# Pairs of steps in a linear recurrence, norms by one scan, residuals on VectorE, and new orders on every engine

## The diff under test

The recurrence is taken in pairs of steps. For 256 pairs, in two groups of 128, the state of every odd token is found by a scan with powers of A squared (7 and 8 levels); its input is A B x of the even token plus B x of the odd one. The output of an even token is then C A times the state of the pair before plus (C B + I) x. The products A B, C B + I and C A are three new matmuls. Tokens are stored even and odd, and the host puts the output in order.

The residuals of stage 1 are added on VectorE; those of stages 0 and 3 and of the odd tiles of stage 2 stay matmuls on TensorE, and those of the even tiles of stage 2 lie in C B + I. The 21 norms come from one matmul, one root, one more matmul and one scan instruction on VectorE. The small spectral results lie in the bank of the contexts. The values are computed at the start, where matmuls on zeros stood, and five such matmuls stand among the score tiles (four before). `scale_w` moves from ScalarE to GpSimd, several dequantisations move to the end, and all orders are new.

```diff
+VARIANCE, DEVIATION, RESULT = 1, 2, 3
+RESIDUAL_ON_PE = tuple((a, b) for a in (2, 3) for b in range(BLK))
 NORMS = 2 * POWER_ITERS + 1
 GAIN = 12.0
 DEQUANT = 1.0 / 127.0
-LEVELS = (7, 8, 9, 9)
-POWERS = max(LEVELS) - 1
+LEVELS = (7, 8)
+POWERS = max(LEVELS)
+GROUPS = len(LEVELS)
 PAD = P // 2
...
-WARM_START, WARM_FOLD, WARM_HIGH, WARM_MID = 5, 1, 2, 1
-WARM_TILES = (12, 14, 16, 18)
+WARM_START, WARM_FOLD = 6, 1
+WARM_TILES = (18, 20, 22, 24, 31)
...
+        def tokens(x, i):
+
+            first = i // 2 * 2 * P + i % 2
+            return x[:, first:first + 2 * P - 1:2]
+
+        def in_bank(stage, i):
+
+            return stage == 0 or (stage, i) in RESIDUAL_ON_PE
+
+        def residuals_added(stage, i):
+
+            return sum(not in_bank(stage, tile) for tile in range(i + 1))
...
-            def roots(third):
-                cols = slice(NORMS // 3 * third, NORMS // 3 * (third + 1))
-                nc.gpsimd.tensor_tensor(nrm[:, cols], nsq[:, cols], halves[:, cols], ALU.pow)._wait_ge(s_spr, 6).then_inc(s_po, 1)
+            def roots():
+                nc.gpsimd.tensor_tensor(nrm[:, :], nsq[:, :], halves[0:3 * NORMS, :], ALU.pow)._wait_ge(s_spr, 6).then_inc(s_po, 1)
+
+            def pick_roots():
+                pool.wait_ge(s_picks, 2)
+                nc.gpsimd.tensor_scalar(picked_nrm[:, :], pick[:, :], nrm[:, 0:1], None, ALU.mult)._wait_ge(s_po, 1).then_inc(s_po, 1)
 
             def gains():
                 pool.wait_ge(s_se, 2)
-                nc.gpsimd.tensor_tensor(root_gain[:, :], gain[:, :], halves[:, 0:1], ALU.pow)._wait_ge(s_const, 8).then_inc(s_gain, 1)
+                nc.gpsimd.tensor_tensor(root_gain[:, :], gain[:, :], halves[0:3, :], ALU.pow)._wait_ge(s_const, 4).then_inc(s_gain, 1)
                 nc.gpsimd.tensor_scalar(eps_scaled[:, :], root_gain[:, :], EPS_NORM, None, ALU.mult)._wait_ge(s_gain, 1).then_inc(s_gain, 1)
 
-            def scale(k):
-                if k == 0:
-                    pool.wait_ge(s_gain, 2)
-                before = ones[0:3, 0:1] if k == 0 else scales[:, k - 1:k]
-                nc.gpsimd.tensor_scalar(scales[:, k:k + 1], before, eps_scaled[:, :], nrm[:, k:k + 1],
-                                        ALU.mult, ALU.add)._wait_ge(s_po, k + 3).then_inc(s_po, 1)
-
             def sigma(step):
 
                 if step == 0:
-                    nc.gpsimd.tensor_tensor(sig[:, 0:1], scales[:, NORMS - 2:NORMS - 1], scales[:, NORMS - 1:NORMS],
-                                            ALU.mult)._wait_ge(s_po, NORMS + 3).then_inc(s_sig, 1)
+                    nc.gpsimd.tensor_scalar(sig[:, 1:2], sig[:, 0:1], sig[:, 0:1], root_gain[:, :], ALU.mult, ALU.mult)._wait_ge(s_sig, 1).then_inc(s_sig, 1)
                 elif step == 1:
-
-                    nc.gpsimd.tensor_scalar(sig[:, 2:3], sig[:, 0:1], sig[:, 1:2], root_gain[:, :], ALU.mult, ALU.mult)._wait_ge(s_sig, 2).then_inc(s_sig, 1)
+                    pool.wait_ge(s_spr, 7)
+                    nc.gpsimd.tensor_scalar(sig[:, 2:3], scales[:, NORMS - 2:NORMS - 1], scales[:, NORMS - 1:NORMS], sig[:, 1:2],
+                                            ALU.mult, ALU.mult)._wait_ge(s_sig, 2).then_inc(s_sig, 1)
                 else:
                     nc.gpsimd.tensor_scalar(dsig[:, :], ident[0:3, 0:3], sig[:, 2:3], None, ALU.mult)._wait_ge(s_sig, 3).then_inc(s_sig, 1)
+
+            def scale_w(to):
+
+                src, m = ((0, 0), (3, 0), (4, 1), (5, 2), (1, 1))[to]
+                nc.gpsimd.tensor_scalar(wn[:, to, :], wabc[:, src, :], rsig[:, m:m + 1], None, ALU.mult)._wait_ge(s_spr, 8).then_inc(s_wn, 1)
...
+            def bias(i):
+
+                if i == 0:
+                    pool.wait_ge(s_late, 16 * LATE)
+                nc.gpsimd.tensor_tensor(x_b[:, i, :], xn[:, 0, i, :], b2[:, :], ALU.add)._wait_ge(s_norm[0][i], RESULT).then_inc(s_xb, 1)
...
-            mask(1, 0); hi(2, 1); lo(2, 1); mask(1, 1); mask(1, 3); roots(0); mask(1, 2); scale(0); hi(3, 0);
-            lo(3, 0); scale(1); scale(2); scale(3); scale(4); scale(5); scale(6); mask(2, 0); scale(7);
-            scale(8); scale(9); mask(2, 1); mask(2, 3); scale(10); mask(2, 2); scale(11); scale(12); scale(13);
-            scale(14); scale(15); scale(16); scale(17); scale(18); scale(19); scale(20); sigma(0); sigma(1);
-            sigma(2)
...
+            hi(0, 0); lo(0, 0); lo(0, 1); hi(1, 0); lo(1, 0); odd_products(); even_products(); mask(0, 0);
+            roots(); lo(1, 1); mask(0, 1); pick_roots(); mask(0, 3); gains(); hi(2, 0); lo(2, 0); sigma(0);
+            sigma(1); mask(0, 2); sigma(2); dequant(1); scale_w(0); lo(2, 1); mask(1, 0); mask(1, 1);
+            scale_w(1); scale_w(2); mask(1, 3); mask(1, 2); lo(3, 0); scale_w(3); scale_w(4); dequant(7);
+            mask(2, 0); dequant(8); mask(2, 1); mask(2, 3); hi(3, 1); mask(2, 2); root(0, 0); root(0, 1); bias(0);
+            root(0, 2); root(0, 3); bias(1); bias(2); dequant(5); dequant(2); bias(3); root(1, 0); root(1, 1);
+            dequant(4); dequant(6); dequant(0); dequant(3); root(1, 2); root(1, 3); root(2, 0); root(2, 1);
+            root(2, 2); root(2, 3); root(3, 0); root(3, 1); root(3, 2); root(3, 3)
...
-            exp(37); exp(38); copy_spectral(7); exp(39); scale_w(0); scale_w(1); scale_w(2); scale_w(3)
-            gelu_table(); copy_power(0); copy_ctx_back(0)
-            copy_ctx_back(1); gelu(0); gelu(1); copy_low(0); gelu(2); copy_low(1); gelu(3); copy_low(2)
-            copy_power(4); copy_t(1, 0); copy_low(3); copy_power(5); copy_input(0); copy_t(1, 1); copy_power(6)
-            copy_input(1); copy_t(1, 2); copy_power(7); copy_t(1, 3); copy_input(2); copy_input(3); silu_table()
-            copy_t(2, 0); silu(0); copy_t(2, 1); silu(1); copy_t(2, 2); silu(2); copy_t(2, 3); silu(3)
...
+            exp(34); exp(35); exp(36); exp(37); exp(38); exp(39); copy_power(0); gelu_table();
+            copy_ctx_back(1); copy_power(1); copy_t(0, 0); copy_power(2); gelu(0); gelu(1); copy_low(0);
+            gelu(2); copy_low(1); gelu(3); copy_low(2); copy_low(3); copy_t(1, 1); copy_power(4);
+            copy_power(5); copy_t(1, 2); copy_input(1); copy_power(6); copy_power(7); silu_table();
+            copy_t(2, 0); copy_t(2, 1); silu(0); silu(1); copy_t(2, 2); silu(2); silu(3)
...
+            def inverse_root():
+                v.reciprocal(sig[:, 0:1], misc[0:3, NORMS - 1:NORMS])._wait_ge(s_spf, 7).then_inc(s_sig, 1)
+
+            def norms():
+                dve.wait_ge(s_gain, 2)
+                v.tensor_tensor_scan(scales[:, :], eps_scaled[:, 0:1].to_broadcast([3, NORMS]), misc[0:3, 0:NORMS], 1.0,
+                                     ALU.mult, ALU.add)._wait_ge(s_spf, 7).then_inc(s_spr, 1)
...
+            def add_residual(stage, i):
+
+                if stage == 1:
+                    dve.wait_ge(s_xb, 1 + sum((1, tile) not in RESIDUAL_ON_PE for tile in range(i)))
+                before = x_b[:, i, :] if stage == 1 else xn[:, stage - 1, i, :]
+                v.tensor_tensor(z[:, stage - 1, i, :], BRANCH[stage][i][:, 0:P], before, ALU.add)._wait_ge(s_y[stage], i + 1).then_inc(s_z[stage - 1], 1)
+
...
-                v.tensor_tensor(state(k + 1, q), STATE[q][:, 0:P], state(k, q), ALU.add)._wait_ge(s_level[q], k + 1).then_inc(s_state[q], 1)
...
+            def add(k, g):
+
+                v.tensor_tensor(state(min(k + 1, LEVELS[0]), g), STATE[g][:, 0:P], state(k, g), ALU.add)._wait_ge(s_level[g], k + 1).then_inc(s_state[g], 1)
...
+            copy_ctx_back(0); moments(0, 0); aggr(0, 0); moments(0, 1); aggr(0, 1); norm(0, 0); norm(0, 1);
+            moments(0, 2); moments(0, 3); aggr(0, 2); copy_t(0, 1); aggr(0, 3); norm(0, 2); norm(0, 3);
+            copy_t(0, 2); copy_t(0, 3); add_residual(1, 0); copy_power(3); moments(1, 0); aggr(1, 0);
+            add_residual(1, 1); moments(1, 1); aggr(1, 1); norm(1, 0); norm(1, 1); add_residual(1, 2);
+            copy_t(1, 0); moments(1, 2); add_residual(1, 3); aggr(1, 2); moments(1, 3); copy_input(0); aggr(1, 3);
+            norm(1, 2); add(0, 0); norm(1, 3); add(1, 0); copy_t(1, 3); add(2, 0); add(3, 0); add(0, 1); add(4, 0);
+            add(1, 1); add(5, 0); add(2, 1); add(6, 0); add(3, 1); moments(2, 0); aggr(2, 0); moments(2, 1);
+            add(4, 1); aggr(2, 1); norm(2, 0); add(5, 1); norm(2, 1); add(6, 1); add(7, 1); moments(2, 2);
+            aggr(2, 2); moments(2, 3); aggr(2, 3); norm(2, 2); norm(2, 3); product(0); product(1); moments(3, 0);
+            aggr(3, 0); copy_t(2, 3); moments(3, 1); aggr(3, 1); product(2); norm(3, 1); product(3); norm(3, 0);
+            moments(3, 2); aggr(3, 2); moments(3, 3); aggr(3, 3); norm(3, 2); norm(3, 3)
...
+            def value(i):
+                return mm(bank_ctx[:, i * P:(i + 1) * P], xT[:, i * P:(i + 1) * P], wkv[:, P:2 * P], start=True, stop=True)
...
-            keep_warm(bank_s1[:, 2, :], WARM_HIGH)
+            value(0); value(1)
             pe.wait_ge(s_hi, 2)
             select(1, 0, 0); select(1, 0, 1)
```

(157 more changed lines are left out.)

280 lines of the change are left out of this document (128 added, 152 removed).

## The program it belongs to

```python
x = layernorm(x + attention(x))          # 16 heads of 8, causal, low-rank keys and values
x = layernorm(x + ffn(x))                # gelu(x U1 V1 + b1) U2 V2 + b2, rank 32
x = layernorm(x + recurrence(x))
x = layernorm(x + swiglu(x))             # integer weights times 1/127, 384 hidden

def _spectral_normalize(W):              # for W_A, W_B and W_C
    u = ones / sqrt(128)
    for _ in range(10):                  # power iteration
        v = W.T @ u; v = v / (norm(v) + 1e-12)
        u = W @ v;   u = u / (norm(u) + 1e-12)
    v = W.T @ u; v = v / (norm(v) + 1e-12)
    return W / (u @ (W @ v))

def recurrence(x):                       # A, Bw, C are the normalised matrices
    xb = x @ Bw.T
    h_t = h_(t-1) @ A.T + xb_t           # over 512 steps
    return h @ C.T
```

## Baseline

| what | value |
|---|---|
| median of 3 runs | 99.76 us (99.56 to 99.91) |
| the profiled execution's own time | 99.67 us |
| its span, slowest core | 98.1 us (cores 97.3 to 98.1) |
| TensorE busy | 91.1 us, 93% of the span |
| VectorE, ScalarE, GpSimd busy | 66.9, 52.6 and 44.8 us |
| share of TensorE in the chain that ended last | 65% |
| share of GpSimd in it | 17%, of which the scales (L468) 7% |

### Its profile

How to read it: one execution, slowest core, us unless ns; L and a number is a source line. 1 busy time by engine, 2 the same in 40 slices (tenths; PEclk the granted TensorE clock), 3 DMA queues, 4 the chain that set the end, 5 groups by cost and what they waited for, 6 DMA issues and landing times.

```text
span 98.1 us, 2414 instructions; the slowest of 8 cores (97.3 to 98.1 us)
## 1 busy us (share of the span) xinstructions
PE 91.1 (93%) x806; PEld 61.0 (62%) x807; DVE 66.9 (68%) x201; ACT 52.6 (54%) x124; POOL 44.8 (46%) x106
## 2 busy tenths in 40 slices
PE   4999899999999999999989799999999999999950
PEld 1343346466768244435245258888789999999940
DVE  3878789998739849999313224994437799766661
ACT  3147763482548737968969488137866710323300
POOL 6504991012986809998897700440242002232240
PEclk9999999999999669999999999999999999999998
DMA  2451665162000000000210000000000000000001
GB/s 9 144 173 47 116 95 75 12 168 79 2 3 8 0 2 4 1 8 0 57 33 0 0 0 0 7 0 0 0 0 0 7 3 0 0 0 7 27 27 53
DMA packets 2787, 2.86 MB, mean 29 GB/s; under 512 B 856, under 2 KB 2232, under 8 KB 2776
## 3 DMA queue, kind: packets, MB, share of 16 engines
q1 hardware_dynamic: 2344, 2.06, 9.5%
q0 software_dynamic: 288, 0.40, 2.1%
q10 hardware_dynamic: 144, 0.26, 0.7%
HBM read 1.64 MB, written 0.26 MB: 19 GB/s over the span
## 4 chain that ended last, share of the span: by engine, by line
PE 65%; POOL 17%; issue 5%; DVE 5%; DMA 3%; ACT 2%; POOLq 1%; ACTq 0%
POOL scales L468 7%; PE bank_s L1196 6%; POOL probs L485 4%; PE bank_s L1157 4%; PE bank_ctx L1022 3%; PE bank_misc L900 3%; POOL nrm L457 3%; DMA w<-w_in 3%; PE bank_s L1206 3%; PE bank_s L822 3%; PE bank_s L958 2%; PE bank_misc L1196 2%; PE bank_misc L1142 2%; PE bank_s L1113 2%; PE bank_s L1096 2%
## 5 line engine op out<-in xcount | busy, mean ns | idle before, releaser
L575 ACT ACTIVATE probs<-bank_s 128x512 f32<-128x512 f32 x40 | 21.7, 597 | 6.8 <-PE bank_s L1000 2.9
L494 POOL TENSOR_TENSOR rstd<-mv,minus_half 128x1 f32<-128x1 f32 x16 | 8.7, 550 | 30.6 <-DVE mv L755 30.5
L690 DVE TENSOR_REDUCE row_max<-bank_s 128x4 f32<-128x512 f32 x16 | 10.6, 686 | 2.4 <-PE bank_s L980 2.4
L1022 PE MATMUL bank_ctx<-probs,v_aug 128*9 128x512 f32 (+3 forms) x128 | 11.8, 462 | 0.3 <-POOL probs L485 0.3
L688 DVE TENSOR_REDUCE row_max<-bank_s 128x1 f32<-128x512 f32 x16 | 10.3, 683 | 1.3 <-PE bank_s L980 1.3
L485 POOL TENSOR_SCALAR_AFFINE_SELECT probs<-probs 128x512 f32<-128x512 f32 x12 | 7.4, 630 | 1.3 <-ACT probs L575 1.3
L979 PE MATMUL bank_s<-causal_x,ident_x 64*128 64x256 bf16 (+1 forms) x40 | 8.0, 259 | 0.0
L758 DVE TENSOR_SCALAR xn<-bank_s,mv,rstd 128x128 f32<-128x128 f32 x16 | 6.4, 403 | 1.9 <-POOL rstd L494 1.9
L749 DVE BATCH_NORM_STATS2 stats<-bank_s 128x6 f32<-128x128 f32 x16 | 4.7, 296 | 4.2 <-PE bank_s L1106 3.4
L468 POOL TENSOR_SCALAR scales<-scales,eps_scaled,nrm 3x1 f32<-3x1 f32 x20 | 6.6, 332 | 1.6
L776 DVE TENSOR_TENSOR h_sb<-bank_s,h_sb 128x128 f32<-128x128 f32 x24 | 6.3, 290 | 0.9 <-PE bank_s L1196 0.7
(11 more groups left out here) (212 smaller groups left out, 229.9 us busy)
## 6 DMA issues: line engine op xcount, KB each, us to landing
wi<-wi_in SPq DMA_DIRECT2D x1, 576.0 KB, 4.7
wabc<-wabc_in SPq DMA_DIRECT2D x1, 384.0 KB, 3.3
qk<-parts SPq DMA_DIRECT2D x6, 64.0 KB
qk<-parts POOLq DMA_DIRECT2D x6, 64.0 KB, 4.3
xT<-xT_in ACTq DMA_DIRECT2D x1, 256.0 KB, 3.3
out<-xn SPq DMA_DIRECT2D x4, 64.0 KB, 1.6
qk<-max_rows SPq DMA_DIRECT2D x12, 2.0 KB
w<-w_in SPq DMA_DIRECT2D x1, 80.0 KB, 3.3
```

Source lines behind the costliest of these rows:

```text
L494: nc.gpsimd.tensor_tensor(rstd[:, stage, i:i + 1], mv[:, stage, i, 1:2], minus_half[:, :], ALU.pow)._wait_ge(s_aggr[stage], i + 1).then_in ...
L575: nc.scalar.activation(prob_tile(n, kind, pp, u), bank_s2[:, k % 3, :], ACT.Exp, scale=SCALE)._wait_ge(s_s2, k + 1).then_inc(s_exp, 1)
L690: best = v.tensor_reduce(row_max[:, n, 0:THIRDS + 1, pp, u], scores.rearrange("p (t c) -> p t c", c=P), AX_X, ALU.max)
L1022: last = mm(bank_ctx[32 * h:32 * h + HD + 1, j * P:SEQ], v_aug[:, j, HPQ * n + h, :], prob_block(n, j, h), start=(j == 0), stop=(j == KEY_ ...
```

## Expected

After the scores, TensorE was taken as the bound, unless a chain of small operations became the limit. Gains 2.0 + 0.8 - 0.9 + 0.7 + 0.4 = 3.0 us gave 96.8 us, range 95.2 to 99.0.

## Measured

Run time went up by 2.9%.

The changed kernel takes 102.69 us (median of 4 runs, 102.47 to 102.75) against 99.80 us: 2.9% more, the ratio 1.0288 with a 95% interval from 1.0257 to 1.032. I had forecast 96.8 us.

The account below looks back on a forecast made before the run.

Parts of the forecast that it names:

- the clock: TensorE from 20 to 35 us, granted 0.92: later fillers may regain up to 0.8 us or nothing, counted as 0.4 us.
- The fillers: Score stage: one more matmul on zeros on TensorE was counted as 0.2 us of cost.
- The recurrence: Scan stage: 12 levels, input copy and norms take about 10.3 us in place of 12.3 us, 2.0 us saved.
- The score stage: Value matmuls (1.09 us) move out and a 0.54 us GpSimd wait goes; less three products and a filler, 0.7 us net.
- From there to the first input of the recurrence: Ahead of the scan: five matmuls fewer give 1.1 us, 0.3 us may be lost to the norm chain; 0.8 us counted.
- Behind the recurrence: After the scan: 0.9 us put back, since more outputs and all the gates still stand in the queue.
- The strongest way to slower: Scan holes lower TensorE's clock and GpSimd dequantising delays inverse deviations: three us each way, 100.6 us; slower had chance 0.08.
- The delay on GpSimd: Dequantising on GpSimd delays the inverse deviations by three microseconds; part of the slower case, chance 0.08.

## Afterwards

### Why the prediction was wrong

**The main cause.** The kernel became slower because in every run two or three of the eight cores were granted half the TensorE clock for about 10 us in the middle of the score stage (27.50 to 37.75 us on core 4 of the profiled run, at 0.50, 1.2 GHz). They took 100.6 to 101.1 us, where the other cores averaged 95.5 us, and the slowest core is the time. What lets them fall is the stretch just ahead with two groups of small matmuls of the spectral normalisation, each six passes with four columns, 1.4 us apart. With these two groups cut from three matmuls to one each and all orders and fillers as in the changed kernel (the norms of W_A then stand in for those of W_B and W_C), no core fell and the kernel took 97.42 us instead of 102.69 us. The saved work is 0.6 us of that. Nor did its cores come at another time: five of eight began their scores at 12.06 us or later, where in the changed kernel both such cores fell.

**The price of a fall.** The cores of one run do not begin their scores together: the first score matmul starts anywhere from 10.7 to 12.7 us in the profiled runs. So spans say little about what a fall costs, and the time from that first score matmul to the core's end says it exactly. It is the same within 0.1 us for all cores of a kernel that do not fall.

| kernel, profiled run | first score matmul, cores that fell | cores that did not fall | from it to the end, fell | did not fall |
|---|---|---|---|---|
| before | 10.74 to 11.44 us (five) | 12.06 to 12.68 us (three) | 86.6 to 86.8 us | 85.2 us |
| changed | 12.07 and 12.27 us (two) | 10.98 to 11.81 us (six) | 88.6 us | 84.1 us |
| changed, fillers at the old places | 11.21 to 11.56 us (six) | 11.88 and 12.45 us (two) | 86.5 us | 84.0 us |
| changed, two groups cut | none | 11.30 to 12.40 us (eight) | | 83.5 us |

A fall in the kernel before, 3.4 us at half clock, cost 1.5 us, and one in the changed kernel, 10.25 us, cost 4.5 us. The slowest core took 98.1 us before (11.44 and 86.7) and 100.8 us after (12.27 and 88.6). These 2.7 us are 1.1 us less work on every core, 3.0 us more for the longer fall, and 0.8 us because the cores that fall are now the ones that begin late, and before were the ones that begin early. Without any fall the latest core of the changed kernel would have ended at 96.4 us, a time of about 98 us. That is an estimate from these rows and the 1.7 us between the slowest span and the time of this run.

**What the prediction had on the clock.** I read that the clock had been 0.92 from 20 to 35 us before and counted 0.4 us of gain, "up to 0.8 us or nothing". This is the step that failed, in sign and size: the cores that set the time now lost 4.5 us to the clock, where those of before had lost 1.5 us. The row had the warning in it. It was core 4 at half clock for 3.4 us:

```profile
32.70:36.10 3.40, 3.40 (x29) 1.15 (x30) 1.85 (x4) 1.46 (x5) 1.53 (x4) 0.50 0.01 1
```

In the 28 runs of the kernel before that stand beside the experiments, 90 of 224 cores fell too (mean clock under 0.985). That cost the kernel little, as it struck cores that were ahead: in the profiled run the fallen ones ended at 97.5 to 98.1 us and the others at 97.3 to 97.9 us. So the stage already stood at the edge, and I priced the edge at what it had cost so far. Then I did not ask what a new order of small matmuls and fillers would do to it.

**The fillers.** Fillers are matmuls on zeros that only keep TensorE at work. I took five in place of four as 0.2 us of cost and a possible help. Their place was the larger matter. The old kernel with its four fillers replaced by five at the new places took 106.91 us against 99.81 us. In the changed kernel the old places gave 101.02 us. But no placing that I tried kept all cores up: eight fillers gave 103.77 us and thirteen 106.74 us. That part of the theory, that enough fillers around the small groups would do, is not borne out. The three fillers at the start did not matter: with them back it still took 102.69 us.

**The two levels of the clock.** The two levels and nothing between them, 1.00 and 0.50 inside a stretch, are what the rows show. By the Trainium skill, page "TensorE: Matmul & The Clock Gate", section "What's actually happening", the gate has just these two states and is set by how busy the array has been recently; the trace agrees on the two levels. Busy time in the profile gave no warning: core 6 ran the same 36 matmul instructions in 3.40 us, from 22.7 to 26.1 us, and did not fall, while core 4 ran them from 24.0 to 27.4 us and fell, and in both the profile calls TensorE busy for 3.40 of 3.40 us. What set them apart in the rows is when they got there. In each of the profiled runs in the table the cores that fell and those that did not are cleanly parted by when their scores began, though it is the early ones in one kernel and the late ones in another. The same section of the Trainium skill says that the window in which the gate's monitor counts runs freely and does not start anew with the kernel. No run here shows the monitor's own timing, so why the early or the late cores fall stays open.

**The recurrence.** Predicted was a stage of 10.3 us in place of 12.3 us, so 2.0 us for matmuls worth 4, since two chains of matmul and add hide their latency less than four. On cores at full clock (core 3 of before, core 6 of after) it went from 12.5 us (71.99 to 84.46) to 11.3 us (70.45 to 81.74): 1.2 us in place of 2.0. The mechanism was right and the term too large. Part of the rest is that VectorE's order puts statistics and norms of the first output between the late adds, and TensorE then waits for a state, 0.38 us at 79.33 us:

```profile
78.99 0.29 DVE L823 TENSOR_TENSOR h_sb<-bank_s,h_sb 128x128 f32<-128x128 f32 x1
79.20 0.18 DVE L786 BATCH_NORM_AGGREGATE mv<-stats 128x2 f32<-128x9 f32 x1
79.33 0.49 PE L1263 MATMUL bank_s<-h_sb,pw 128*128 128x128 f32 x2 [0.38 <-DVE h_sb L823]
```

**The other terms.** Counted from the first score matmul, on the same two cores. The score stage (to the end of the last product with the values) should have become 0.7 us shorter, since the value matmuls left it and a wait of 0.54 us went; it went from 45.3 to 45.2 us, 0.1 us. One matmul of the residual now stands in it that I had not counted there (at 52.12 us on core 6); where the rest of the 0.7 us went was not found. That its end came 1.2 us earlier (57.41 to 56.21) is for the most part that core 6 began 1.1 us earlier (10.98 against 12.06), which is not the change: over all eight cores the first score matmul came at 11.6 us before and at 11.5 us after. From there to the first input of the recurrence 0.3 us was gained (14.6 to 14.2 us) where I had 0.8: fewer matmuls did not give what their number says, and why was not tested. Behind the recurrence 0.5 us was given back where I had 0.9. In sum the work became 1.1 us shorter (85.2 to 84.1 us), against 2.6 us predicted without the clock. So even at full clock the forecast promised more than twice what the change gave.

**The strongest way to slower.** I had named it: a lower clock for several microseconds, at 100.6 us, with a chance of 0.08. The kind was right; the place was not, for I put it into the holes of the scan. Its sum does not come out either: three microseconds for each of its two delays on top of 96.8 us are 102.8 us, not 100.6 us. TensorE has holes there now (32.02 of 35 us busy from 58 us on core 6, 34.72 us on core 3 before), but the granted clock stayed at 1.00. It fell where TensorE was full of small work. The delay on GpSimd, the other half of that rival, did not show: behind the scores TensorE of core 6 had no wait that GpSimd ended.

### What to carry to other kernels

Where the rows show a granted clock under 1 in some stretch, on some cores or in some runs, treat every change of order in it as able to cost microseconds, and look at each core apart: the mean of the cores had improved here while the time got worse. Compare cores, and kernels, from a common instruction on and not from the start of the span, or a late start passes for a gain or a loss of the change. Full busy time does not mean that the clock holds; many tiny matmuls in a row are the suspects, and cutting them did what fillers could not. Fillers are a tuning for one order; when the order changes, their places have to be measured again.

### What the runs showed of the hardware that was not expected

The length of a fall differs widely for like causes, all at 0.50: 3.4 us in the kernel before, 10.25 us in the changed one, 6.8 us with its fillers at the old places, 17.1 us in two of the variants, and 23.9 us at most, with the groups moved later. The price goes with the length: 3.4 us cost 1.5 us, 6.8 us cost 2.5 us, 10.25 us cost 4.5 us and 17.1 us (with thirteen fillers) cost 7.1 us, each against the cores of the same run that did not fall. That is about 0.4 us for each us at half clock, with TensorE busy all the time.

More fillers did not make falls go away: with thirteen, 7 of 32 cores fell, one of them for 17.1 us, where with five it was 9 of 32; with the four at their old places 63 of 80 fell, mostly for about 7 us. Whether it is the narrow operands, the few columns or the weight loads of the small groups that count was not told apart. Operands of 50 rows alone do not do it, for they stayed when the two groups were cut.
